# Store order and tile grouping of the last two sequences in a recurrent attention and mixture-of-experts kernel

## What was changed

Sequence i = 6 takes the route of the six before it: a GpSimd DMA adds x into slot 0 of `x_ring`, and SyncE stores all of it at once. For i = 7, x is loaded into slot 1 of `x_ring` once the store of i = 5 has landed. The output of i = 7 is handled as three pieces: tiles 0 and 1 together in one bank, then tile 2, then tile 3. The addition of the first piece is done by GpSimd, the others by VectorE. SyncE stores piece 1 first, then 0, then 2, all behind the store of i = 6.

```diff
--- before.py
+++ after.py
@@ -91,7 +91,6 @@
         raw_qkv = sb("raw_qkv", [P, 3, C, D])
         raw_sw = sb("raw_sw", [P, 3, C, D])
         raw_gate = sb("raw_gate", [E, D])
-        x_last = raw_sw[:, 0:2, :, :].rearrange("p n c d -> p (n c) d")
         w13 = sb("w13", [P, 2, E, C, H])
         w2_sb = sb("w2_sb", [P, E, D])
         M_hi = sb("M_hi", [P, C, D], F32R)
@@ -193,7 +192,7 @@
             route logits_max shifted route_exp inv_sum scored counted rows_ready
             h1_done h3_done h_silu_done h_mult_done h_hi h_lo o_done gate_done gated summed0 summed1
             bc_done one_hot_done gathered rows_silu rows_hi rows_lo pair_one_hot_done accumulated0 accumulated1
-            inv_part wqk_loaded sum_ready sum_turned pairs_ready last_tile_done last_gate_done last_gated x6_loaded x7_loaded added6 stored6 x0_hi x0_lo x0_turned gate_loaded x0_part x0_stats x0_var x0_rstd pairs_turned pairs_kept pairs_out spread0 spread1 last_summed bias_loaded""".split()
+            inv_part wqk_loaded sum_ready sum_turned pairs_ready last_tile_done last_gate_done last_gated last_added x0_hi x0_lo x0_turned gate_loaded x0_part x0_stats x0_var x0_rstd pairs_turned pairs_kept pairs_out spread0 spread1 last_summed bias_loaded""".split()
         s = {n: sem(n) for n in names}
 
         x_v = x.rearrange("b (t p) d -> b p t d", p=P)
@@ -201,6 +200,7 @@
         block = ctx.enter_context(nc.Block())
 
         LOOP1 = B - 2
+        LAST_PIECES = (slice(0, 2), slice(2, 3), slice(3, 4))
         WARM_UP = 30
         ROUTE = 20
         ROUTED = 2 + ROUTE * B
@@ -255,26 +255,24 @@
             sp.wait_ge(s["pairs_out"], 16)
             load_pairs(1)
             load_pairs(2)
-            sp.wait_ge(s["x_turned"], C * B)
-            sp.dma_start(xn[:, :, :], x_v[sequence(B - 2), :, :, :]).then_inc(s["x6_loaded"], 16)
-            sp.wait_ge(s["sw_turned"], 3)
-            sp.dma_start(x_last, x_v[0, :, :, :]).then_inc(s["x7_loaded"], 16)
             for i in range(B - 2):
                 if i + 3 < B:
                     load_pairs(i + 3)
                 store(i)
 
-            for half in range(2):
-                t2 = slice(2 * half, 2 * half + 2)
-                sp.wait_ge(s["added6"], half + 1)
-                sp.dma_start(out_v[sequence(B - 2), :, t2, :], xn[:, t2, :]).then_inc(s["stored6"], 16)
-            for t in range(T):
-                sp.wait_ge(s["last_summed"], t + 1)
-                sp.dma_start(out_v[0, :, t:t + 1, :], x_last[:, t:t + 1, :]).then_inc(s["last_stored"], 16)
-            for n in range(2):
-                sp.wait_ge(s[f"out_stored{n}"], 16 * (B // 2 - 1))
-            sp.wait_ge(s["stored6"], 16 * 2)
-            sp.wait_ge(s["last_stored"], 16 * T)
+            sp.wait_ge(s["out_stored1"], 16 * (B // 2 - 1))
+            load_x(sequence(B - 1), B - 1)
+            store(B - 2)
+
+            for n in (1, 0, 2):
+                tiles = LAST_PIECES[n]
+                if n == 0:
+                    sp.wait_ge(s["last_added"], 1)
+                else:
+                    sp.wait_ge(s["last_summed"], n)
+                sp.dma_start(out_v[0, :, tiles, :], x_ring[:, (B - 1) % 2, tiles, :]).then_inc(s["last_stored"], 16)
+            sp.wait_ge(s["out_stored0"], 16 * (B // 2))
+            sp.wait_ge(s["last_stored"], 16 * len(LAST_PIECES))
 
 
         @block.gpsimd
@@ -382,8 +380,13 @@
                 pool.wait_ge(s["gated"], 2 * (i + 1))
                 pool.dma_start(x_ring[:, i % 2, :, :], x_v[sequence(i), :, :, :], accum_op=ALU.add).then_inc(s[f"summed{i % 2}"], 16)
 
-            for i in range(B - 2):
+            for i in range(B - 1):
                 add_x(i)
+
+            pool.wait_ge(s["x_loaded"], 16 * B)
+            pool.wait_ge(s["last_gated"], 1)
+            slot = x_ring[:, (B - 1) % 2, LAST_PIECES[0], :]
+            nc.gpsimd.tensor_tensor(slot, slot, gate[:, LAST_PIECES[0], :], ALU.add).then_inc(s["last_added"], 1)
 
 
         @block.tensor
@@ -717,10 +720,11 @@
             nc.tensor.transpose(bc_bank[:, 0:PAIRS], sum_w[0:PAIRS, :], ident[0:PAIRS, 0:PAIRS]).then_inc(s["sum_turned"], 1)
             pe.wait_ge(s["gate_done"], 2 * i)
             routed_out()
-            pe.wait_ge(s["h_lo"], C * B)
+            shared_out(i, 0)
+
             pe.wait_ge(s["rows_silu"], RB * B)
-            for t, dst in enumerate((o_bank, acc_bank, g_bank, bc_bank)):
-                out_tile(t, dst[:, 0:D], onto=t == 0).then_inc(s["last_tile_done"], 1)
+            for t, dst in ((2, g_bank), (3, bc_bank)):
+                out_tile(t, dst[:, 0:D]).then_inc(s["last_tile_done"], 1)
 
 
         @block.scalar
@@ -894,9 +898,9 @@
                 act.wait_ge(s["o_done"], 2 * i + half + 1)
                 if isinstance(i, int) and i < 2:
                     act.wait_ge(s["xn_done"], B - 1 + i)
-                else:
+                elif i < B - 1:
                     act.wait_ge(s[f"out_stored{i % 2}"], 16 * (i // 2))
-                to = x_ring[:, i % 2, :, :]
+                to = gate if i == B - 1 else x_ring[:, i % 2, :, :]
                 nc.scalar.activation(to[:, 2 * half:2 * half + 2, :].rearrange("p t d -> p (t d)"), o_bank[:, :],
                                      ACT.Silu).then_inc(s["gate_done"], 1)
 
@@ -936,8 +940,9 @@
             silu_out(i - 1, 1)
             h_high(i, 0)
             h_high(i, 1)
-            for t, src in enumerate((o_bank, acc_bank, g_bank, bc_bank)):
-                act.wait_ge(s["last_tile_done"], t + 1)
+            silu_out(i, 0)
+            for t, src in ((2, g_bank), (3, bc_bank)):
+                act.wait_ge(s["last_tile_done"], t - 1)
                 nc.scalar.activation(gate[:, t, :], src[:, 0:D], ACT.Silu).then_inc(s["last_gate_done"], 1)
 
 
@@ -1364,20 +1369,27 @@
             gate_attn(i - 1, 1).then_inc(s["gated"], 1)
             h_low(i, 0)
             h_low(i, 1)
-            def add_x6(half):
-                t2 = slice(2 * half, 2 * half + 2)
-                dve.wait_ge(s["gated"], 2 * (i - 1) + half + 1)
-                nc.vector.tensor_tensor(xn[:, t2, :], xn[:, t2, :], x_ring[:, (i - 1) % 2, t2, :], ALU.add).then_inc(s["added6"], 1)
-
-            dve.wait_ge(s["x6_loaded"], 16)
-            add_x6(0)
-            add_x6(1)
-            dve.wait_ge(s["x7_loaded"], 16)
-            for t in range(T):
-                dve.wait_ge(s["last_gate_done"], t + 1)
-                nc.vector.tensor_tensor(gate[:, t, :], gate[:, t, :], attn_all[:, t, :], ALU.mult).then_inc(s["last_gated"], 1)
-                dve.wait_ge(s["last_gated"], t + 1)
-                nc.vector.tensor_tensor(x_last[:, t, :], x_last[:, t, :], gate[:, t, :], ALU.add).then_inc(s["last_summed"], 1)
+            dve.wait_ge(s["x_loaded"], 16 * B)
+            def times_attn(n):
+
+                tiles = LAST_PIECES[n]
+                if n == 0:
+                    dve.wait_ge(s["gate_done"], 2 * i + 1)
+                else:
+                    dve.wait_ge(s["last_gate_done"], n)
+                nc.vector.tensor_tensor(gate[:, tiles, :], gate[:, tiles, :], attn_all[:, tiles, :], ALU.mult).then_inc(s["last_gated"], 1)
+
+            def plus_x(n):
+                tiles = LAST_PIECES[n]
+                slot = x_ring[:, i % 2, tiles, :]
+                dve.wait_ge(s["last_gated"], n + 1)
+                nc.vector.tensor_tensor(slot, slot, gate[:, tiles, :], ALU.add).then_inc(s["last_summed"], 1)
+
+            times_attn(0)
+            times_attn(1)
+            plus_x(1)
+            times_attn(2)
+            plus_x(2)
 
 
 # ---- launch: one core; inputs and output as the reference has them ----
```

## The computation

```python
xn = layernorm(x)                                   # x: (8, 512, 256)
s = softmax(causal(xn@WQ @ (xn@WK).T / 16)) @ (xn@WV)
xf = xn.reshape(-1, 256)
# scores, topk_idx, weights from softmax(xf @ w_gate.T), bias, groups
routed = silu(gmm(w * xf[flat_idx], w1)) * gmm(w * xf[flat_idx], w3) @ w2
shared = silu(xf @ sw1.T) * (xf @ sw3.T) @ sw2.T
g = silu(shared.at[flat_idx].add(routed))
out = x + s * g
```

## Baseline

| | |
|---|---|
| median time, three runs | 243.04 us (239.97 to 243.28) |
| the profiled execution's own time | 243.04 us |
| its span, first to last instruction | 241.0 us |
| busy share of PE, DVE, ACT, POOL | 97%, 74%, 60%, 23% |
| mean granted TensorE clock | 0.986 |
| chain that ended last, PE share | 93% |

### Profiler output for the unedited kernel

The page is one execution under the profiler, slowest core; times in us unless marked ns, Lnnn a source line. Parts: engine busy times, 40 slices in busy tenths (PEclk is TensorE's granted clock), DMA queues, the critical chain, the costliest instruction groups (busy, mean ns, idle before and its releaser), DMA issues.

```text
span 241.0 us, 4709 instructions
## 1 busy us (share of the span) xinstructions
PE 232.7 (97%) x1565; PEld 207.3 (86%) x1565; DVE 179.1 (74%) x588; ACT 144.9 (60%) x392; POOL 55.5 (23%) x108
## 2 busy tenths in 40 slices
PE   7899999999999999999999999999999999999983
PEld 5788898998989989899899899888989889898943
DVE  3878569887888879877867854676785867768765
ACT  2453755756558556475575514779678696868722
POOL 5220812706318155082011000001120201202000
PEclk9999999999999999999999959999999999999999
DMA  6699430110200200000000000106739456384513
GB/s 174 196 326 309 133 90 1 38 52 1 88 3 2 85 3 1 4 0 0 3 0 0 1 3 0 50 22 194 126 103 209 60 164 111 107 168 93 134 45 132
DMA packets 18759, 19.46 MB, mean 81 GB/s; under 512 B 1064, under 2 KB 17712, under 8 KB 18736
## 3 DMA queue, kind: packets, MB, share of 16 engines
q1 hardware_dynamic: 15568, 16.02, 21.1%
q0 software_dynamic: 3168, 3.15, 9.0%
HBM read 14.95 MB, written 4.21 MB: 80 GB/s over the span
## 4 chain that ended last, share of the span: by engine, by line
PE 93%; DMA 2%; DVE 2%; ACT 1%; issue 1%; SPq 1%; DVEq 0%; ACTq 0%
PE bank L392 85%; PE bank L485 4%; PE bank L440 3%; DMA raw_qkv<-in_L_attn_WK 2%; DVE raw_sw L1380 1%; DVE w L1378 1%; PE bank L557 1%; PE bank L414 0%; SPq L220 0%; DVE arena L950 0%; ACT xT_hi_all L732 0%; ACT arena L732 0%; ACT probs L732 0%; ACT attn_all L732 0%; SPq L222 0%
## 5 line engine op out<-in xcount | busy, mean ns | idle before, releaser
L392 PE MATMUL bank<-xT_hi_all,arena 128*128 128x512 f32 (+3 forms) x256 | 80.4, 369 | 0.7 <-DVE arena L950 0.7
L392 PE MATMUL bank<-arena 128*128 128x256 f32 (+2 forms) x560 | 77.7, 287 | 0.3 <-ACT attn_all L732 0.3
L392 PEld LDWEIGHTS bank<-arena 128*128 128x128 f32 (+1 forms) x560 | 72.8, 188 | 4.9 <-issue 0.8
L732 ACT ACTIVATE arena<-bank 128x512 fp32r<-128x512 f32 (+4 forms) x84 | 36.2, 452 | 28.6 <-PE bank L392 27.0
L392 PEld LDWEIGHTS bank<-xT_hi_all,arena 128*128 128x128 f32 x256 | 47.0, 189 | 6.8 <-DVE arena L950 0.9
L950 DVE TENSOR_TENSOR arena<-bank,arena 128x264 fp32r<-128x264 f32 (+4 forms) x83 | 41.3, 507 | 14.3 <-ACT arena L732 14.1
L392 PE MATMUL bank<-xT_lo_all,arena 128*128 128x512 f32 (+3 forms) x128 | 45.8, 358 | 0.0
L383 POOL DMA_DIRECT2D x_ring<-in_L_attn_x x6 | 7.9, 1317 | 80.7 <-DVE x_ring L1316 80.7
L392 PEld LDWEIGHTS bank<-xT_lo_all,arena 128*128 128x128 f32 x128 | 24.2, 189 | 2.1
L732 ACT ACTIVATE attn_all<-bank,row_inv 128x256 f32<-128x256 f32 x32 | 15.2, 474 | 17.5 <-PE bank L392 16.7
L762 ACT ACTIVATE probs<-bank,neg_max 128x128 f32<-128x128 f32 (+3 forms) x32 | 17.0, 530 | 10.0 <-DVE neg_max L1006 10.0
(11 more groups left out here) (129 smaller groups left out, 378.8 us busy)
## 6 DMA issues: line engine op xcount, KB each, us to landing
x_ring<-in_L_attn_x SPq DMA_DIRECT2D x7, 512.0 KB, 3.5
x_ring<-in_L_attn_x POOLq DMA_DIRECT2D x6, 512.0 KB, 6.0
out<-x_ring SPq DMA_DIRECT2D x6, 512.0 KB, 4.3
spread<-pairs SPq DMA_DIRECT2D x14, 128.0 KB, 3.7
w_sb<-in_L_ffn_w SPq DMA_DIRECT2D x1, 1024.0 KB, 11.2
raw_sw<-in_L_ffn_sw SPq DMA_DIRECT2D x3, 256.0 KB, 4.3
x_ring<-in_L_attn_x SPq DMA_DIRECT2D x2, 256.0 KB, 3.0
xn<-in_L_attn_x SPq DMA_DIRECT2D x1, 512.0 KB, 5.3
```

Of the source, the lines that this page charges most:

```text
L392: return nc.tensor.matmul(dst, lhsT, rhs, start=start, stop=stop, skip_group_check=True, **kw)
L732: return nc.scalar.activation(dst, src, ACT.Copy, scale=scale)
```

## Timing with the edit

The edit cost 0.90% of the run time.

| | before | after |
|---|---|---|
| median time | 239.85 us (20 runs) | 242.13 us (20 runs) |
| ratio, 95% interval | | 1.0090 (1.0068 to 1.0111) |
| the profiled execution's own time, its span | 243.04 us, 241.0 us | 242.6 us, 240.8 us |
| mean granted TensorE clock in it | 0.986 | 0.994 |

The change costs 0.9%, about 2.3 us by the medians. The median of before is 3.2 us lower than the one the prediction started from. Some executions of either kernel have a stretch at the lower of TensorE's two clock levels and take 1.7 us longer or more (two of the first three runs of before, the profiled one among them, and 9 of the 31 timed beside the first four experiments); the ratio leaves out the longest of them and counts the rest, so the medians are given beside it.

The account below looks back on a forecast made before the run. TensorE was taken to bound the kernel up to 237.1 us, then a DMA chain ending at 242.6 against 241.0; that 1.6 us loss on a 243.04 us start gave 244.6 us, between 242.0 and 246.4.

Parts of the forecast that it names:

- The starting level: Whole kernel: the old kernel's time, 243.04 us, to which the forecast loss of 1.6 us was added.
- What sets the end: After TensorE's last tiles: a DMA chain replaces VectorE's chain, the last byte landing at 242.6 us against 241.0.
- The accumulating DMA: Adding x for i = 6: starts at 230.96 us when the gate is multiplied, takes 6.0 us, done at 236.9.
- The stores behind it: End of span: 512 KB store of i = 6 takes 4.3 us, pieces of i = 7 up to 2.3 more.
- VectorE's end: Arithmetic of i = 7: shorter by grouping two tiles and GpSimd's addition, ending at 238.6 us, a 0.1 us gain.
- The late load of x for i = 7: Before the tail: starts at 229.3 us, lands at 232.8, 3 us before the first multiply; costs nothing unless delayed.

Follow-up runs that it names:

- the first four experiments: Changed kernel with i = 6 put back, old with only i = 6 changed, changed with longer warm-up, changed with VectorE-only additions: 240.92, 242.23, 240.83, 242.32 us.

## Looking back

### Why the forecast was wrong in its time and right only in part in its mechanism

The main cause: the output of sequence i = 6 now waits for an accumulating DMA that starts only when its gate is finished, so that its 512 KB store leaves after TensorE's last work, and the last pieces of i = 7 queue behind it. With that part alone put back the kernel took 240.92 us (ratio 1.0028) against 242.13 (1.0090); with that part alone applied it took 242.23 (1.0068). More than half of the measured loss hangs on one coincidence: a 16 KB packet of TensorE's instructions falls into that accumulating DMA. With the packet moved ahead of it, by 18 more warm-up matmuls at the same number of columns in all, the changed kernel took 240.83 us (ratio 1.0009, 0.9975 to 1.0043): 1.3 us less by the medians, 0.8% by the ratios.

The other 0.9 us or so has a second cause. With i = 6 put back only the new handling of i = 7 is left, and those 240.92 us are 0.95 us above the old kernel by the medians (the ratio, 0.9991 to 1.0064, by itself doesn't settle it), and the trace has VectorE's last addition 0.9 us later. Once the packet is out of the way, this chain of VectorE sets the end: the queue of stores then waited 1.7 us for it, and 0.3 us in the changed kernel. The route of i = 6 isn't free without the packet either: alone and with the packet moved it took 240.62 us, 0.74 us above the old kernel by the medians (ratio 1.0016, 0.9973 to 1.0059), less than these runs settle.

Below, times are from the span's start, and the tail is the stretch from the end of the multiply of the gate of i = 6 by attention to the end of the span.

Point by point:

- **The starting level: the step that failed.** The forecast of 244.6 us was a start of 243.04 us plus 1.6 us. The start was the median of three runs, and the profiled execution, at 243.04, had a stretch at clock 0.50 (26 matmuls in 5 us where the changed kernel did 42). The profile's page showed it, one digit 5 in the row of granted clocks and a mean of 0.986. Twenty runs put the old kernel at 239.85 us, so against its true level the forecast was a loss of 4.75 us, about twice the measured 2.3. From 239.85 the same sum gives 241.5 us; measured were 242.13.
- **What sets the end: right as measured, by luck.** The forecast said that the end turns from VectorE's chain into the chain multiply, accumulating DMA, store, pieces. The queue's waits show it: it waited 10.3 us for the accumulating DMA and 0.3 us for VectorE. But it is so only with the instruction packet, of which the forecast knew nothing. With the packet moved, the DMA landed after 5.5 us and the queue then waited 1.7 us for VectorE; with the 6.0 us of the forecast it would still have waited about 1.2 us (an estimate from these numbers).
- **The accumulating DMA: sized too small.** 6.0 us were taken, the median of its six forerunners. It was issued 0.3 us after the multiply and took 7.7 us, so the store left 8.05 us after the multiply's end, 2.05 more than forecast.
- **The stores behind it: sized too large.** 5.7 us were taken from the issue of the store of i = 6 to the end (4.3, and 1.4 of the up to 2.3 for the pieces). It was 4.9 us: one megabyte went at about 345 GB/s without a gap, and the 512 KB store landed after 3.0 us and not 4.3, the old median. The two errors went opposite ways: a tail of 13.0 us where 11.6 was forecast and the old kernel took 10.0. Without the packet the tail was 11.4 us, close to the forecast, but with VectorE at its end.
- **VectorE's end: wrong, and hidden.** Forecast was a gain of 0.1 us; measured from the same event it ended 0.9 us later (236.47 against 235.59). The grouping lets the first silu start 0.7 us later. Hidden behind the late store it cost nothing in the changed kernel. With i = 6 put back the kernel was still 0.95 us above the old one by the medians, and 0.98 us with all additions on VectorE as well. Both ratios (1.0028 and 1.0027) have intervals that just hold 1, so this cost is very likely and not proven by them.
- **The late load of x for i = 7: right.** Issued at 225.12, landed after 3.4 us at 228.5; wanted at 233.2.

The Trainium skill, "Runtime: NRT & Kernel Launch", section "Instruction fetch mechanics", has instructions arrive in blocks of 16 KiB, 256 instructions each, by a DMA queue of the engine's own, and calls the cost of crossing a block mostly hidden. The trace agrees on the block: 13 packets and 0.21 MB on that queue. TensorE wasn't held up by the one at 230 us (its 24 last matmuls took 3.13 us in the old kernel and in the changed one), but here it is not hidden from the data that share the DMA engine: the landing took 7.7 us with it and 5.5 us without.

### What to carry to other kernels

The last store of a kernel should wait for as little as possible: load the residual early and add it on an engine that has time left (VectorE in the old kernel), rather than by a DMA that can start only when its operand is finished. When a transfer stands on the path to the end, look at the instruction queue in the trace as well: a packet inside it made its landing later by 1 to 2 us here, and whether it falls there depends on how many instructions the engine has run before. And before a time is forecast, read the clock row: a profile with a stretch at the lower clock isn't the level to add to.

### What the runs showed of the hardware

- Accumulating DMAs of 512 KB landed after 6.8, 7.0, 7.2, 7.4 and 7.7 us with an instruction packet in their middle (starting 2.0 to 4.7 us after the issue), after 5.5 to 5.8 us where the packet came 5.0 to 5.2 us after it, and after 5.4 to 6.1 us with none inside, but for one. That one, issued at 164.47 in the old kernel with only i = 6 changed, took 7.2 us with no packet inside; it moved only 57 to 91 GB/s in its first microsecond, and why is open. So a packet isn't the only thing that delays a landing. The window from 164.4 to 171.6 us of that run:

```profile
GB/s 0 0 0 0 0 0 0 0 0 0 0 0 11 40 68 57 91 80 80 91 159 137 148 176 193 193 193 193 211 239 250 199 137 131 154 142 171 188 250 205
```

- The packet held an engine for 0.96 us alone, which is 6.0% of the 16 engines' time from 228 to 229 us (changed kernel with the longer warm-up):

```profile
q8 instruction: 1, 0.02, 6.0%
```

- It held it for 14.8% = 2.4 us in the changed kernel from 230 to 231 us, where it shared the engine:

```profile
q0 software_dynamic: 107, 0.11, 74.9%
q8 instruction: 1, 0.02, 14.8%
```

- The accumulating DMA of the changed kernel moved 128 to 236 GB/s, mostly 160 to 200, before its trickle, and the plain stores behind it about 345 GB/s.
- VectorE's addition of 128x256 took 1.37 us beside GpSimd's addition and 0.42 us without it; GpSimd's took 1.30 us for 128x512. The Trainium skill, "SBUF — State Buffer", section "Who interferes with whom", says that a VectorE instruction with two SBUF inputs contends with a GpSimd instruction that reads SBUF. The trace agrees: VectorE's addition, started 0.22 us after GpSimd's at 234.09, ended at 235.68, 0.29 us after GpSimd's end, so most of it waited for the other to finish.
- The queue's three last issues took 2.03 us with the megabyte under way, and 1.35 us with i = 6 put back and stored earlier.
